# Sixteen-head attention on eight cores: a new order of VectorE work, one chain of reciprocal roots, a third PSUM bank for the output projection

### Which function is being tuned?

```python
B, N, DIM = (2, 1024, 512);  H, DK, DV = (16, 64, 128)
qg = split_heads(layernorm(x) @ Wqg);  kv = split_heads(layernorm(x) @ Wkv)
queries, gates = qg[..., :DK], qg[..., DK:]
keys, values   = kv[..., :DK], kv[..., DK:]
queries, keys, values = l2norm(queries), l2norm(keys), l2norm(values)
sim  = einsum('bhid,bhjd->bhij', queries, keys)
r    = 1.0 / (exp(ls_iaw) + 1.0)
attn = square(relu(1.0 - r * (1.0 - sim)))
aggr = einsum('bhij,bhjd->bhid', attn, values)
n    = norm(aggr)
out  = tanh(n) * (aggr / n) * tanh(silu(gates)) * exp(ls_hws)
x    = x + layernorm(out @ Wo)       # then fp4 FFN, grouped causal attention, ternary FFN
```

### What was edited?

It does four things. In the turns, the sums of squares for keys, values and queries of the next head and for the result of the head before are written into one tile, and one chain of roots serves both where both fall together (first half of the turn); queries, values' low part and keys' low part then come ahead of attention tile 3, and in the second half the queries come ahead of attention tile 6 and their low part ahead of tile 7. In the turns of heads 14 and 15, TensorE's list is rearranged: in head 15 the gates are turned later, in head 14 the tail has its own order; VectorE's list of the last turn is rearranged too. At the start, the norms of the second half of head 0 move behind the low parts of its keys and queries, and ScalarE takes keys and queries earlier. In the output projection, a third PSUM bank (half of the tile that held the attention sums) holds results in turn with the two before, and the low part of tile 2's first chunk is made ahead of the statistics of tile 0. The diff:

```diff
...
             pe.wait_ge(s_lhs_lo, nth[t, c] + 1)
-            if c == 0 and t >= 2:
-                pe.wait_ge(s_u, t - 1)
+            if c == 0 and t >= len(y_ps):
+                pe.wait_ge(s_u, t - len(y_ps) + 1)
             for k in range(a, b):
...
                 for i, j in PAIRS:
-                    mm = pe.matmul(y_ps[t % 2][:], part_of(t, c)[i][:, k - a, :], w[j][:, k, :],
+                    mm = pe.matmul(y_ps[t % len(y_ps)][:], part_of(t, c)[i][:, k - a, :], w[j][:, k, :],
                                    start=(k == 0 and (i, j) == PAIRS[0]), stop=(k == kc - 1 and (i, j) == PAIRS[-1]))
...
                     dve.wait_ge(s_hat, t - 1)
+            if between and t == 0:
+                split_lo(dve, 2, 0)
             both = more and t > 0
...
             dve.wait_ge(s_mm, nth[t, CH - 1] + 1)
-            y = y_ps[p][:]
+            y = y_ps[t % len(y_ps)][:]
             if y_scale is not None:
...
             dve.wait_ge(s_u, t + 1)
-            if t < NT - 2:
+            if t < NT - 2 and not (between and t == 0):
                 split_lo(dve, t + 2, 0)
...
-    ss = [st.sb(f"ss{h}", [P, HALF, 4]) for h in range(2)]
     rn = [st.sb(f"rn{e}", [P, NT, 4]) for e in range(2)]
-    tmp4 = st.sb("tmp4", [P, HALF, 4])
-    e_ss, e_rn, e_n, e_tn, e_tmp = (st.sb(f"e{i}", [P, NT]) for i in range(5))
+    sums, root, tmp = (st.sb(x, [P, 4 * HALF + NT]) for x in ("sums", "root", "tmp"))
+    e_rn, e_n, e_tn = (st.sb(f"e{i}", [P, NT]) for i in range(3))
...
                 project(n + 1, 7)
-            if b:
+            if b and m:
                 turn_gates(pe, n - 1, 0)
             similar(n, 5)
-            if b:
+            if b and m:
                 turn_gates(pe, n - 1, 1)
...
+            if m and not l:
+                similar(n, 6)
+                aggregate(n, 4)
+                similar(n, 7)
+                aggregate(n, 5)
+                aggregate(n, 6)
+                turn_queries(n + 1, 1)
+                similar(n + 1, 0)
+                turn_keys(n + 1, 1)
+                aggregate(n, 7)
+                similar(n + 1, 1)
+                return
             similar(n, 6)
+            if not m:
+                turn_gates(pe, n - 1, 0)
             aggregate(n, 4)
...
             similar(n, 7)
+            if not m:
+                turn_gates(pe, n - 1, 1)
             if l:
...
         read(0, 7)
+        keys_hi(0, 0)
         weights_hi(1)
+        queries_hi(0, 0)
         squares(0, 1)
-        keys_hi(0, 0)
-        queries_hi(0, 0)
         keys_hi(0, 1)
...
-        def norms(n, h):
+        of_half, of_back = slice(0, 4 * HALF), slice(4 * HALF, 4 * HALF + NT)
+        def half_sums(n, h):
             dve.wait_ge(s_sq, 2 * n + h + 1)
-            dve.tensor_reduce(ss[h][:], squares_of, AX.X, ALU.add).then_inc(s_red, 1)
+            four = sums[:, of_half].rearrange("p (t c) -> p t c", c=4)
+            dve.tensor_reduce(four, squares_of, AX.X, ALU.add).then_inc(s_red, 1)
             dve.wait_ge(s_red, 2 * n + h + 1)
-            link(dve.tensor_tensor(ss[h][:, :, 2], ss[h][:, :, 2], ss[h][:, :, 3], ALU.add))
+            link(dve.tensor_tensor(four[:, :, 2], four[:, :, 2], four[:, :, 3], ALU.add))
+        def back_sums(n):
+            dve.wait_ge(s_bsq, 2 * n + 2)
+            link(dve.tensor_reduce(sums[:, of_back], by_token, AX.X, ALU.add))
+        def roots(lo, up):
+            rsqrt(link, dve, root[:, lo:up], sums[:, lo:up], tmp[:, lo:up])
+        def half_norms(n, h):
             y = rn[n % 2][:, h * HALF:(h + 1) * HALF, :]
-            rsqrt(link, dve, y, ss[h][:], tmp4[:])
-            link(dve.tensor_scalar(y, y, 1 / NORM_EPS, None, ALU.min))
+            link(dve.tensor_scalar(y, root[:, of_half].rearrange("p (t c) -> p t c", c=4), 1 / NORM_EPS, None, ALU.min))
             dve.tensor_scalar(y[:, :, 1], y[:, :, 1], scal[:, 0, n:n + 1], None, ALU.mult).then_inc(s_rn, 1)
+        def back_norms(n):
+            dve.tensor_tensor(e_n[:], sums[:, of_back], root[:, of_back], ALU.mult).then_inc(s_back, 1)
+            link(dve.tensor_scalar(e_rn[:], root[:, of_back], 1 / NORM_EPS, None, ALU.min))
...
-        def back_sums(n):
-            dve.wait_ge(s_bsq, 2 * n + 2)
-            link(dve.tensor_reduce(e_ss[:], by_token, AX.X, ALU.add))
-            rsqrt(link, dve, e_rn[:], e_ss[:], e_tmp[:])
-            dve.tensor_tensor(e_n[:], e_ss[:], e_rn[:], ALU.mult).then_inc(s_back, 1)
-            link(dve.tensor_scalar(e_rn[:], e_rn[:], 1 / NORM_EPS, None, ALU.min))
         def gates(n):
...
             attention(n, 1)
-            if m:
-                norms(n + 1, 0)
+            half_sums(n + 1, 0)
...
                 back_sums(n - 1)
-            if m:
-                values_lo(n + 1, 0)
-                queries(n + 1, 0)
+                roots(0, 4 * HALF + NT)
+                back_norms(n - 1)
+            else:
+                roots(0, 4 * HALF)
+            half_norms(n + 1, 0)
+            queries(n + 1, 0)
+            values_lo(n + 1, 0)
+            keys_lo(n + 1, 0)
             attention(n, 3)
-            if m:
-                keys_lo(n + 1, 0)
-            if m:
-                queries_lo(n + 1, 0)
+            queries_lo(n + 1, 0)
             if b:
...
             attention(n, 5)
-            if m:
-                norms(n + 1, 1)
+            half_sums(n + 1, 1)
+            roots(0, 4 * HALF)
+            half_norms(n + 1, 1)
+            queries(n + 1, 1)
             attention(n, 6)
-            if m:
-                queries(n + 1, 1)
+            queries_lo(n + 1, 1)
             attention(n, 7)
-            if m:
-                queries_lo(n + 1, 1)
-                values_lo(n + 1, 1)
-                attention(n + 1, 0)
-                keys_lo(n + 1, 1)
+            values_lo(n + 1, 1)
+            attention(n + 1, 0)
+            keys_lo(n + 1, 1)
...
             back_sums(n - 1)
+            roots(4 * HALF, 4 * HALF + NT)
+            back_norms(n - 1)
             wo.split_lo(dve, 1)
+            attention(n, 3)
+            gates(n - 1)
             wo.split_lo(dve, 2)
-            attention(n, 3)
+            attention(n, 4)
             wo.split_lo(dve, 3)
-            gates(n - 1)
-            attention(n, 4)
-            wo.split_lo(dve, 4)
             out(n - 1, 0)
+            attention(n, 5)
             out(n - 1, 1)
-            attention(n, 5)
-            wo.split_lo(dve, 5)
-            wo.split_lo(dve, 6)
+            for k in range(4, 6):
+                wo.split_lo(dve, k)
             attention(n, 6)
-            wo.split_lo(dve, 7)
-            wo.split_lo(dve, 8)
+            for k in range(6, 9):
+                wo.split_lo(dve, k)
             attention(n, 7)
...
         enter.moments(dve, 1)
-        enter.xt_lo(dve, 4)
-        enter.xt_lo(dve, 5)
-        norms(0, 0)
-        enter.xt_lo(dve, 6)
-        enter.xt_lo(dve, 7)
-        values_lo(0, 0)
+        for t in range(HALF, NT):
+            enter.xt_lo(dve, t)
+        half_sums(0, 0)
+        roots(0, 4 * HALF)
+        half_norms(0, 0)
         queries(0, 0)
         weights_lo(1)
-        norms(0, 1)
         keys_lo(0, 0)
...
         keys_lo(0, 1)
+        values_lo(0, 0)
+        half_sums(0, 1)
+        roots(0, 4 * HALF)
+        half_norms(0, 1)
+        queries(0, 1)
         values_lo(0, 1)
-        queries(0, 1)
         queries_lo(0, 1)
...
         back_sums(LAST)
+        roots(4 * HALF, 4 * HALF + NT)
+        back_norms(LAST)
         out0.split_lo(dve, 1, 1)
...
             out0 = finish_tokens(out_st, None, K, lambda t: tokens[t], lambda t: after_attention[t], kc=H0, src=K["oT"], w=(wo_hi, wo_lo),
-                                 y_ps=y_ps, tr_ps=tr_ps, bufs=(lhs, x_sb, new_sb, hat_sb, u_sb), chunks=((0, 8), (8, 15), (15, 16)),
+                                 y_ps=[*y_ps, gu_ps[1][0]], tr_ps=tr_ps, bufs=(lhs, x_sb, new_sb, hat_sb, u_sb), chunks=((0, 8), (8, 15), (15, 16)),
                                  w_ready=wo.ready, src_ready=lambda act, t, c: heads.out_ready(act, c),
```

### What does the profiler show before the change?

How to read it: one execution, slowest core, us unless ns; L and a number is a source line. 1 busy time by engine, 2 the same in 40 slices (tenths; PEclk the granted TensorE clock), 3 DMA queues, 4 the chain that set the end, 5 groups by cost and what they waited for, 6 DMA issues and landing times.

```text
span 1266.1 us, 16268 instructions; the slowest of 8 cores (1257.3 to 1266.1 us)
## 1 busy us (share of the span) xinstructions
PE 1141.1 (90%) x5886; PEld 924.5 (73%) x5886; DVE 903.4 (71%) x1996; ACT 708.5 (56%) x999; POOL 34.5 (3%) x86
## 2 busy tenths in 40 slices
PE   4699999999999999999997889999999987999796
PEld 3688778877887888888886567877888776432495
DVE  4457898789878987898888666676765865675445
ACT  3567777777777777777776523423222321667333
POOL 0000000000000000000000000000000014200000
PEclk9899999999999999999999899999999987899889
DMA  4101110111011101110102202234431121000232
GB/s 117 25 2 25 25 26 1 25 26 25 1 26 26 26 1 25 26 25 1 26 1 75 59 17 67 66 84 113 112 94 50 53 59 43 1 17 1 59 99 68
DMA packets 54271, 51.28 MB, mean 41 GB/s; under 512 B 11952, under 2 KB 41008, under 8 KB 54192
## 3 DMA queue, kind: packets, MB, share of 16 engines
q1 hardware_dynamic: 54192, 50.25, 15.3%
HBM read 47.62 MB, written 2.62 MB: 40 GB/s over the span
## 4 chain that ended last, share of the span: by engine, by line
PE 49%; DVE 31%; ACT 9%; issue 8%; DMA 1%; SPq 1%; DVEq 0%; ACTq 0%
PE heads_fill L679 9%; PE heads_sim L360 8%; DVE heads_a_lo L1139 6%; DVE heads_a_hi L1138 4%; PE heads_fill L1425 4%; PE heads_agg_ps L1425 4%; PE heads_fill L1884 4%; DVE heads_ss L1092 3%; ACT heads_aff L897 2%; ACT heads_w L834 2%; PE heads_agg_ps L1907 2%; DVE heads_q_two L1103 2%; ACT heads_aff L891 2%; PE heads_sim L709 2%; PE heads_sim L710 1%
## 5 line engine op out<-in xcount | busy, mean ns | idle before, releaser
L679 PE MATMUL heads_fill<-heads_w,xT_hi 128*128 128x384 f32 x1024 | 267.8, 342 | 12.2 <-DVE heads_k_hl L1115 9.7
L679 PEld LDWEIGHTS heads_fill<-heads_w,xT_hi 128*128 128x128 f32 x1024 | 185.7, 190 | 25.6 <-DVE heads_k_hl L1115 16.2
L679 PE MATMUL heads_fill<-heads_w,xT_lo 128*128 128x384 f32 x512 | 173.0, 338 | 0.0
L1139 DVE SCALAR_TENSOR_TENSOR heads_a_lo<-heads_aff,heads_rn,heads_a_hi 128x1024 fp32r<-128x1024 f32 x120 | 154.1, 1284 | 4.2
L891 ACT ACTIVATE heads_aff<-heads_sim,scal,heads_rn 128x1024 f32<-128x1024 f32 x120 | 144.8, 1206 | 18.3 <-PE heads_sim L710 18.3
L1138 DVE TENSOR_SCALAR heads_a_hi<-heads_aff,heads_rn 128x1024 fp32r<-128x1024 f32 x120 | 90.1, 751 | 79.1 <-ACT heads_aff L897 62.7
L840 ACT ACTIVATE heads_qkvg<-heads_fill 128x384 f32<-128x384 f32 x128 | 62.6, 489 | 117.0 <-PE heads_fill L679 117.0
L897 ACT ACTIVATE heads_aff<-heads_aff 128x1024 f32<-128x1024 f32 x120 | 126.9, 1058 | 1.0
L709 PE MATMUL heads_sim<-heads_q,heads_k_hl 128*128 128x512 f32 x256 | 108.9, 425 | 1.5 <-DVE heads_q L1109 1.5
L710 PE MATMUL heads_sim<-heads_q,heads_k_hl 128*128 128x512 f32 x256 | 101.7, 397 | 0.0
L728 PE MATMUL heads_agg_ps<-heads_a_hi,heads_v 128*128 128x512 f32 x240 | 98.4, 410 | 1.7 <-DVE heads_a_lo L1139 1.7
(11 more groups left out here) (268 smaller groups left out, 2082.0 us busy)
## 6 DMA issues: line engine op xcount, KB each, us to landing
heads_w_raw<-in_Wkv SPq DMA_DIRECT2D x15, 384.0 KB, 5.6
gu_raw_gu<-in_gu_words SPq DMA_DIRECT2D x11, 512.0 KB, 5.1
out_wo_raw<-in_Wo SPq DMA_DIRECT2D x16, 256.0 KB, 5.4
heads_w_raw<-in_Wqg SPq DMA_DIRECT2D x15, 256.0 KB, 4.9
gu_sc_gu<-in_gu_scales SPq DMA_DIRECT2D x11, 256.0 KB, 5.5
gu_raw_down<-in_down_words SPq DMA_DIRECT2D x11, 256.0 KB, 3.5
layer_raw_w<-in_gate SPq DMA_DIRECT2D x11, 256.0 KB, 3.2
layer_raw_w<-in_up SPq DMA_DIRECT2D x11, 256.0 KB, 4.2
```

Source lines behind the costliest of these rows:

```text
L679: mm = pe.matmul(out, xT[i][:, k, t * P:(t + 1) * P], w[j][:, k, :], start=(k == 0 and (i, j) == PAIRS[0]), stop=(k == KD - 1 and (i, j) = ...
L1139: dve.scalar_tensor_tensor(out=a_lo[j % 2][:], in0=aff[j % 2][:], scalar=by, in1=a_hi[j % 2][:].bitcast(F32), op0=ALU.mult, op1=ALU.subtra ...
```

### How long did it take before?

| what | value |
|---|---|
| time, median of 3 runs | 1266.19 us (1264.98 to 1267.51) |
| the profiled execution | 1267.99 us; span of its slowest core 1266.1 us |
| spans of the 8 cores | 1257.3 to 1266.1 us |
| TensorE matmuls (PE) | 1141.1 us busy, 90% of the span |
| VectorE (DVE) | 903.4 us, 71% |
| ScalarE (ACT) | 708.5 us, 56% |
| granted TensorE clock, 8 cores | 0.968 to 0.977 of full speed |
| one attention tile on DVE, L1138 and L1139 | 751 ns and 1284 ns |
| one turn in the middle (start of L1097 to the next, 499.16 to 541.22 us) | 42.06 us |
| chain of roots for 16 columns on DVE (497.06 to 499.16 us) | 2.10 us |
| chain of roots for 8 columns on DVE (503.32 to 505.34 us) | 2.02 us |

### Did it help?

Change in run time: -2.2%.

The changed kernel takes 1239.27 us (median of 8 runs, 1235.47 to 1242.05) against 1266.40 us before (8 runs): ratio 0.9781, 95% interval 0.9765 to 0.9796, 27.1 us less. Some executions of a kernel are 1.5 to 9% longer, with a lower granted clock on one die (four cores); the medians, ratios and intervals given here are of the others.

The account below looks back on a forecast made before the run. TensorE was taken to bound the heads, standing still mainly for VectorE. Second half -21, first half +4, output projection -4.6, start -4 and last two turns -4 gave about -29.6 us, so 1237 us, range 1224 to 1254.

Parts of the forecast that it names:

- The second half of a turn: Heads: with queries ahead of attention tile 6, TensorE's 1.56 us wait vanishes in about 14 turns, 21 us gained.
- The first half: Heads: merged chain brings queries hardly earlier, gates' wait replaces keys'; loss of 0.3 us a turn, 4 us in all.
- the turns: Steady turns of the heads, both halves: 21 us gained in the second, 4 us lost in the first.
- The start: Kernel start: of the 7.15 us wait, 4 us counted, since 4 us of norms leave VectorE's list ahead of the keys.
- the sum: Whole kernel: -21 + 4 - 4.6 - 4 - 4, about -29.6 us, so 1237 us.
- The last two turns: End of the heads: query wait of 4.8 us and gates' 4.1 us shrink; 4 of these 8.9 us counted.
- The output projection: Output projection: the 4.64 us wait goes, through the third bank and early low part; 4.6 us gained.
- The rival: Turns: delayed attention tiles 3, 6, 7 starve TensorE's sums, 2.4 us in 15 turns, 36 us, about 1272 us; slower: 0.04.

### Why the forecast of 1237 us came out, and where its terms were off

**The main cause.** The change made the kernel 27.1 us faster (1266.40 to 1239.27 us) because VectorE scales the queries of the next head one attention tile earlier in the second half of each turn. TensorE had stood still there for 1.56 us in nearly every turn. With that one move made alone in the kernel before, the time fell to 1236.81 us, 29.2 us less, and a turn from 42.07 to 40.20 us. The merged chain of roots is not a cause: with two chains again the changed kernel took 1229.68 us, 9.6 us less than with one. The rest of the change about cancels: its start and its output projection gain 5.5 and 4.6 us on core 1, the merged chain costs 0.68 us in each turn, and the new order of the last two turns about 2 us.

**The second half of a turn was forecast at 21 us, 1.56 us in 14 turns.** The mechanism was right, the size too small: alone it gives 1.87 us a turn. An idle time in the profile runs from the end of one matmul to the start of the next; in an unbroken stream the next starts before that end. From start to start the gap was 1.95 us with the wait and 0.24 us without it. Besides, the first turn had a longer wait, 2.45 us, with 3.4 us at 1.2 GHz behind it; with this move alone 0.61 us of the wait is left, that stretch runs at 2.4 GHz, and the kernel gains 3.2 us between the first queries of heads 1 and 2, on core 1.

**The first half was forecast as a loss of 0.3 us a turn, since the merged chain stands right ahead of the queries and a wait for the gates would replace that for the keys.** The direction was right and the wait for the gates appeared, 17.1 us in 14 waits, where there had been only one, of 4.1 us. The loss is 0.63 us a turn: 40.83 us with the whole change, 40.20 us with the second half's move alone; the size was off by a factor of two. All of it is the merging, not the new place of the values and keys: with these left in their new place and the chain split in two, a turn took 40.15 us. The half's chain used to run between attention tiles 1 and 2, where VectorE waits for ScalarE anyhow; merged, it leaves 3.11 us of idle time there (0.48 us before) and puts 0.6 us more ahead of the queries and the gates. In sum the turns were forecast at -17 us; the first queries of head 14 come 18.8 us earlier, counted from the first sum of attention.

**The start was forecast at 4 us; it gave 5.5 us on core 1.** The wait for the keys' low part fell by 3.7 us, about the 4 us of norms that left VectorE's list ahead of them. One of two waits for the transposed tokens (1.39 us) vanished, and TensorE was busy 3.3 instead of 4.7 us at 1.2 GHz behind the long wait; the sum had counted neither.

**The last two turns were forecast at 4 us; they gave 0.5 us**, from the first queries of head 14 to the copy of the last sum. This step failed. It took two long waits as if they could be shortened by themselves. The new order trades them for others: 4.95 us for attention tile 6 instead of 2.98 us for the queries in head 14, and waits of 1.46 and 1.02 us for tiles in head 15. With the old order of these turns in the changed kernel, the stretch from the first queries of head 15 is 1.7 to 2.1 us shorter, so the new order is a loss. The 4 us were to be had without it: with the second half's move alone, and the old order of these turns, the stretch from the first queries of head 14 took 95.87 us on core 1, 4.6 us less than before (100.46).

**The output projection was forecast at 4.6 us; it gave 4.6 us.** It was put down to the third bank and the early low part together, and it takes both. With the bank but without the early low part, the wait of 4.64 us is back. The early low part with two banks was not tried, but TensorE then has to wait for VectorE's result of tile 0, which in the kernel before ended only 1.3 us before TensorE went on, so it could save at most 1.3 us.

**So the sum came out, 29.6 forecast against 27.1 us, partly by luck, by terms that cancel:** the start 1.5 us better, the turns 1.8 us better, the tail 3.5 us worse. In the traces the changed part ends 29.5 to 31.9 us earlier on the eight cores, up to 2.6 us of which is an earlier arrival of the tokens in that execution. A part was in no term: TensorE's work at 1.2 GHz up to there fell from 22.6 to 11.4 us on core 1, which is up to 5.6 us by an estimate (half of the difference), spread over the gains named above. Behind it a stretch at 1.2 GHz in the second attention layer costs some cores about 6 us, in both kernels, and the time is that of the slowest core. The fastest core of an execution took 1255.5 us before (median of 7 executions) and 1226.4 us after (of 9), 29.1 us less; so about 2 us of what the changed part gains does not reach the time of the slowest core.

**The rival, that later attention tiles would starve TensorE's sums, did not come about in the steady turns:** TensorE's wait for tiles there is nil, all of it lies in the first and in the last two turns. VectorE, in fact, had idle time left behind tile 7 (1.40 us in the turn that was looked at).

### What carries over to other kernels?

On an engine that works in order, an instruction saved is worth nothing where the engine would have waited, and can cost if its work moves out of that wait; before two chains are merged, ask in which gap each of them runs, and which waiter stands behind the merged one. Find the piece that the bottleneck engine waits for and move it ahead of pieces that have slack, one at a time, and follow the next wait downstream: a gain ends where the next consumer (here the gates) becomes the last. When a tail of several dependent waits is reordered, add up all the waits of the new order, not the two longest of the old one.

### What did the runs show of the hardware?

A wait of TensorE cost more than the idle time the profile gives for it: 1.56 us idle was 1.71 us from start to start, since matmuls of 0.40 us (128x512) start 0.23 to 0.24 us apart in a stream. The Trainium skill, "TensorE: Matmul & The Clock Gate", section "Step-by-step: what each phase is for", says that the drain of one matmul overlaps the fill of the next; the rows agree (starts 503.85 and 504.09 us, duration 0.40 us).

The clock added to the price of a long wait: four transposes behind the wait of 4.82 us took 1.11 us at a granted clock of 0.5 (1.2 GHz), and 0.66 us behind one of 1.56 us, at 1.0 (2.4 GHz).

A chain of ten dependent small VectorE instructions took nearly the same time at three widths: 2.02 us for 8 columns, 2.10 us for 16, 2.17 us for 24. The Trainium skill, "VectorE: DVE Perf Modes", section "The TRN2 errata — SBUF-src ops pay a fixed extra latency per instruction", speaks of a fixed cost per instruction; the three numbers agree, as 16 columns more add 0.15 us to 2.02. Merging saved about 2 us a turn of VectorE's time, and none of the kernel's.
